# A fused embedding, attention and gated-attention kernel: two broadcast loads replaced by products with ones, and new issue orders on four engines

## The chip, the cores and the metric

The program runs on one core of a Trainium2 chip. The metric is the device time of one execution in microseconds (us); lower is better. A core has five engines that run their own instruction queues in order and meet only at semaphores: TensorE (PE, matrix products), VectorE (DVE), ScalarE (ACT), GpSimd (POOL) and SyncE (SP, which here only starts transfers). A change of the order inside one queue therefore changes what each engine waits for.

## The reference, cut to what matters

```python
# 16 sequences x 128 positions, C = 192 channels
h = layernorm(word_emb[ids] + type_emb[types] + pos_emb[pos]) * gamma + beta      # embedding
x = layernorm(h)                                                                  # first attention
q, k, v = split(x @ in_proj_weight.T + in_proj_bias)      # 12 heads of 16; attention over the 16 sequences
attn = softmax(normalize(q) @ normalize(k).T * exp(min(logit_scale, log 100)))    # per position, per head
h = h + (attn @ v * head_scale) @ out_w.T + out_b
h = h + gated_causal_attention(layernorm(h))              # second phase, 3 experts, untouched by the change
```

## The kernel before, in words

**First attention.** The 2048 rows are cut into T = 16 tiles of 128 rows: 8 positions times 16 sequences. A tile passes through a pipeline, and six to seven tiles are in it at once. In order, with the helper that issues each piece:

- rows: POOL gathers word rows (`gather`, L420) and later adds rows of a table position+type in DRAM to them by an indirect transfer with addition (`gather_pt`, L430). The table `pos_type` is made by DVE (L820) and stored by ACT's queue (L577). Tile 0 instead gathers three sets of rows that DVE adds (`first_rows`, L876 and L878).
- embedding norm: `embed_stats` (DVE), `rstd1` (POOL, L473 and L475), `centre` and `normalise` (DVE); second norm: `stats2` (DVE), `rstd2` (POOL), `normalise2` (DVE, L912 and L913, writes `xn`).
- `x_transpose` (PE, L1208), `copy_xt` (ACT), the q, k, v product `qkv_wide` (L1218) and `qkv_narrow` (L1223) into PSUM `psAC`, `copy_qk` and `copy_v` (ACT).
- head norms: `squares` (POOL, L509), `square_sums` (DVE, L919), `seed_norms` (ACT), then small DVE steps `norm_first`, `norm_square`, `norm_better` (L934), `norm_second` (L938, L941), `norm_square_again`, `norm_last`; `units` (DVE, L955); high and low halves in fp16 by `unit_hi` (ACT) and `unit_lo` (POOL, L514 and L515).
- for three groups g of four heads: `transposes` (PE, L1233, into one PSUM region of `psB`), `copy_qkt` (ACT, L627), `scores` (PE, L1244, into `psS`), `maxima` (DVE, L962). Then `max_transpose` (PE, L1249), `copy_max` (ACT), and for each g `scores_t` (PE, L1261 and L1262, into `psT`), `exps` (ACT, L637), `weighted` (PE, L1275, into `psD`).
- `copy_pv` (ACT), `back_transpose` (PE, L1282), `attn_out` (DVE, L967 and L970), `out_transpose` (PE, L1288), `copy_ot` (ACT), `project` (PE, L1298), `residual` (DVE, L977, writes `h1t`), and SP stores `h1t` into `hb`.

Each engine has one function `stages(s, b, on)` that lists these calls for step s, each with the tile s - d that it works on; `tiles` calls it for s = -1 to 22. So the order on an engine is written out by hand and is the same in every step; only calls whose tile exists are issued. No planner is involved. PSUM regions and two-deep buffers make an engine wait for the readers of the tile before.

**Weights.** `w_in` is centred: its last row is subtracted from all rows, so the last row is loaded spread over 128 partitions (`wl_f`, 288 KB), and `type_emb` is loaded spread too (`type_tab`, 192 KB), both on SP's queue. `centre_w` (DVE, L825 and L828) stands ahead of the tile steps on DVE. On POOL, `first_ahead` (two `gather_pt`, two `gather`) stands in step 0 between `rstd1(0)` and `rstd2(0)`. `keep_warm` on PE issues dummy products at the start. The second phase begins when all `h1t` rows are in `hb`, and is not touched.

Of the kernel before, what the change touches and what calls it, by code (L numbers as in the profile page):

```python
# [17 lines left out]
ALU = mybir.AluOpType  # L18
# [9 lines left out]
P = 128  # L28
# [6 lines left out]
def block_kernel(nc, word_ids, type_ids, pos_ids, word_emb, pos_emb, type_emb, gamma, beta,  # L35
# [29 lines left out]
    with ctx:  # L65
# [20 lines left out]
        type_tab = sb("type_tab", [P, 2, C])  # L86
# [16 lines left out]
        wl_f = sb("wl_f", [P, 2, QV])  # L103
# [78 lines left out]
        s_tb = sem("tables_added")  # L182
        s_wc = sem("w_in_centred")
# [156 lines left out]
        def tiles(stages):  # L340

            for s in range(-1, T + LAST + 1):
                stages(s, s % 2, lambda off: 0 <= s - off < T)
# [13 lines left out]
        def _(sp):  # L357
            sp.dma_start(ids_w[:], word_ids).then_inc(s_ids, 16)
            sp.dma_start(ids_p[:], pos_ids).then_inc(s_idx, 16)
            sp.dma_start(type_tab[:].rearrange("p a c -> p (a c)"),  # L360
                         type_emb.rearrange("a c -> (a c)").partition_broadcast(P)).then_inc(s_tabs, 16)
# [5 lines left out]
            sp.dma_start(wl_f[:].rearrange("p a n -> p (a n)"), w_in[C - 1, :].partition_broadcast(P)).then_inc(s_win, 16)  # L367
# [45 lines left out]
        def _(pool):  # L413
# [11 lines left out]
            def gather_pt(t):  # L425
                if t == 1:
# [6 lines left out]

            pool.wait_ge(s_ids, 16)
# [11 lines left out]
            pool.affine_select(out=own_pos[:], in_=own_pos[:], compare_op=ALU.is_ge, fill=0.0, base=L - 1,  # L446
                               pattern=[[L, NPOS]], channel_multiplier=-1).then_inc(s_own, 1)
# [71 lines left out]
            def stages(s, b, on):  # L519
                if s == 1:  # L520
                    mask_rows(0)
                if s == 2:
                    mask_rows(1)
                if on(0):
                    rstd1(s, b)
                if s == 0:
                    first_ahead()
                if s == T:
                    causal_mask()
                if on(1):  # L530
                    rows_ahead(s - 1, 1 - b)
                if on(0):
                    rstd2(s, b)
                if on(3):
                    unit_lo(s - 3, 1 - b)
                if s == T + 3:
                    clear_keys()
                if on(1):
# [966 lines left out]
```

## Time and profile before

| | us |
|---|---|
| median of three runs | 278.32 (277.84 to 279.41) |
| the profiled execution | 276.05 |
| its span, first to last instruction | 274.3 |
| first attention, to the last `residual` | 0 to 178.5 |
| second phase | 182.1 to 274.3 |

The profile names an instruction by engine and line, output and input. The engine whose idle time is near zero in a stretch sets the pace there; "idle before" names what ended a wait. The median lies 2.3 us above the profiled execution.

### The profile page before, as it was taken

The numbers are of one execution on the slowest core, as the hardware profiler recorded it, in microseconds if no ns is written. First come the engines' busy times: TensorE is split into PE (matmuls) and PEld (weight loads), VectorE is DVE, ScalarE is ACT, GpSimd is POOL, SyncE is SP. The second block draws the span as 40 slices with busy tenths as digits, with TensorE's granted clock in tenths as the row PEclk, the third lists the DMA queues.
The fourth block names the chain that finished last, engine by engine and source line by source line (L and its number), as shares of the span: only waits on it lengthen the run. The fifth ranks groups of instructions, "written<-read, shape, count | busy, mean of one in ns | idle before, by whom it ended". The sixth has DMA issues, their size and how long they took to land.

```text
span 274.3 us, 6580 instructions
## 1 busy us (share of the span) xinstructions
PE 217.0 (79%) x2211; PEld 154.0 (56%) x2211; DVE 197.3 (72%) x626; ACT 161.8 (59%) x461; POOL 118.8 (43%) x188
## 2 busy tenths in 40 slices
PE   5202856879888889888889888799798877999985
PEld 5101323445555556555556554547788866888874
DVE  7644477899999999999997764136567527778772
ACT  0100223687777777777778876204988894666650
POOL 5367589677677777676542135012332310000000
PEclk9955555799999999999999999799999999999999
DMA  4832011111212112211100000000000000011011
GB/s 98 260 55 50 0 29 32 15 33 29 45 29 45 29 33 45 45 30 32 20 12 17 18 14 21 24 18 0 2 0 1 2 1 2 0 41 48 30 61 57
DMA packets 11499, 9.09 MB, mean 33 GB/s; under 512 B 3142, under 2 KB 10922, under 8 KB 11466
## 3 DMA queue, kind: packets, MB, share of 16 engines
q0 software_dynamic: 3024, 3.25, 6.4%
q1 hardware_dynamic: 7450, 4.92, 6.2%
q10 hardware_dynamic: 992, 0.51, 0.9%
q8 instruction: 18, 0.29, 0.5%
q14 instruction: 15, 0.12, 0.2%
HBM read 5.32 MB, written 1.77 MB: 26 GB/s over the span
## 4 chain that ended last, share of the span: by engine, by line
DVE 33%; PE 27%; issue 15%; POOL 12%; ACT 6%; DMA 4%; SPq 1%; POOLq 0%; DVEq 0%; ACTq 0%
PE psT L1418 4%; DVE nwt_y L934 4%; DVE nmx L962 4%; POOL rs L475 4%; DVE xn L912 3%; DMA wl_f<-in_w_in 3%; POOL word L430 3%; DVE xn L913 2%; PE psT L1365 2%; PE psS L1388 2%; DVE ssq L919 2%; PE psD L1275 2%; PE psS L1298 2%; PE psT L1409 2%; PE psAC L1218 1%
## 5 line engine op out<-in xcount | busy, mean ns | idle before, releaser
L962 DVE TENSOR_REDUCE nmx<-psS 128x4 f16<-128x512 f32 x48 | 32.9, 686 | 8.8 <-PE psS L1244 7.7
L637 ACT ACTIVATE et<-psT 128x512 f32<-128x512 f32 x48 | 28.9, 603 | 8.4 <-PE psT L1262 7.9
L627 ACT ACTIVATE qkt<-psB 128x512 f16<-128x512 f16 x48 | 28.5, 595 | 4.5 <-PE psB L1233 3.6
L430 POOL DMA_INDIRECT word<-pos_type_d,ids_c x15 | 24.7, 1646 | 2.9 <-issue 2.9
L1218 PE MATMUL psAC<-wi_f,xt 128*128 128x288 f32 x64 | 23.4, 496 | 1.5 <-ACT xt L589 1.5
L1208 PE MATMUL psAC<-ident,xn 128*128 128x128 f32 x16 | 5.2, 323 | 20.2 <-DVE xn L913 19.4
L1233 PE MATMUL psB<-ident_h,qks 128*128 128x128 f16 x192 | 19.7, 227 | 1.6 <-POOL qks L515 1.6
L1275 PE MATMUL psD<-et,vaug 128*32 128x128 f32 x384 | 20.4, 285 | 0.3 <-ACT et L637 0.3
L473 POOL TENSOR_TENSOR ve<-mv,eps 128x1 f32<-128x1 f32 x32 | 7.2, 224 | 30.0 <-DVE mv L907 15.5
L475 POOL TENSOR_TENSOR rs<-ve,minus_half 128x1 f32<-128x1 f32 x32 | 18.1, 565 | 2.5
L1261 PE MATMUL psT<-nmt,mm_lhs 64*128 64x128 f16 x192 | 16.8, 220 | 2.4 <-ACT et L637 1.5
L420 POOL DMA_INDIRECT word<-in_word_emb,ids_w x16 | 16.5, 1033 | 4.3 <-issue 3.0
L912 DVE TENSOR_SCALAR xn<-h,mv,rs 128x128 f32<-128x128 f32 x16 | 8.9, 557 | 11.2 <-POOL rs L475 10.6
L1262 PE MATMUL psT<-qkt 48*128 48x128 f16 x192 | 16.6, 217 | 0.0
L622 ACT ACTIVATE qks<-unit 128x384 f16<-128x384 f32 x32 | 16.3, 516 | 0.5 <-DVE unit L955 0.5
L1244 PE MATMUL psS<-qkt 64*128 64x128 f16 x192 | 14.0, 223 | 2.8 <-DVE nmx L962 1.6
L1288 PE MATMUL psD<-ident,oa 128*128 128x128 f32 x32 | 7.1, 305 | 11.1 <-DVE oa L970 11.1
L1261 PEld LDWEIGHTS psT<-nmt,mm_lhs 64*128 64x128 f16 x192 | 8.9, 94 | 12.3 <-issue 11.1
L1218 PEld LDWEIGHTS psAC<-wi_f,xt 128*128 128x128 f32 x64 | 12.9, 225 | 5.1 <-ACT xt L589 2.7
L514 POOL TENSOR_TENSOR qks<-unit,qks 128x192 f16<-128x192 f32 x16 | 8.7, 542 | 16.4 <-ACT qks L622 16.4
L1233 PEld LDWEIGHTS psB<-ident_h,qks 128*128 128x128 f16 x192 | 11.2, 99 | 7.6 <-POOL qks L515 2.5
L1298 PE MATMUL psS<-wo_s,ot 128*128 128x192 f32 x64 | 14.8, 356 | 0.5 <-ACT ot L649 0.5
(216 smaller groups left out, 644.6 us busy)
## 6 DMA issues: line engine op xcount, KB each, us to landing
hb<-h1t SPq DMA_DIRECT2D x16, 96.0 KB
out<-sq SPq DMA_DIRECT2D x8, 192.0 KB, 2.0
wi_f<-in_w_in SPq DMA_DIRECT2D x1, 288.0 KB
wl_f<-in_w_in SPq DMA_DIRECT2D x1, 288.0 KB
word<-in_word_emb,ids_w POOLq DMA_INDIRECT x16, 2.8
word<-pos_type_d,ids_c POOLq DMA_INDIRECT x15, 3.5
type_tab<-in_type_emb SPq DMA_DIRECT2D x1, 192.0 KB, 4.9
pos_type_d<-pos_type ACTq DMA_DIRECT2D x1, 192.0 KB, 5.8
```

What stands on the lines that cost most here:

```text
L430: pool.indirect_dma_start(word[:, t, :], None, pos_type_d, bass.IndirectOffsetOnAxis(ids_c[:, t:t + 1].bitcast(U32), 0), compute_op=ALU.ad ...
L475: pool.tensor_tensor(rs[:], ve[:], minus_half[:, 0:1], ALU.pow).then_inc(s_own, 1)
L627: act.activation(qkt[b][:, g, :, :].rearrange("p a n -> p (a n)"), trb, ACT.Copy).then_inc(s_qkt, 1)
L637: act.activation(et[b][:, 2 * g:2 * g + 2, :, :].rearrange("q j p c -> q p j c"), psT[:, :, 0:2 * P].rearrange("q p (j c) -> q p j c", j=2 ...
L912: dve.tensor_scalar(xn[b][:, 0:P], h0[:, t, 0:P], mv2[b][:, 0:1], rs2[b][:, 0:1], ALU.subtract, ALU.mult)
L962: dve.tensor_reduce(dst, psS[:, :, 0:2 * P].rearrange("q p (j c) -> q p j c", j=2), AX.X, ALU.max, negate=True).then_inc(s_mx, 1)
L1218: pe.matmul(psAC[:, p, 0:QV], xt[b][:, 0, :], wi_f[:, p, :], start=True, stop=False, skip_group_check=True)
L1233: m = pe.transpose(trb[:, i * P:(i + 1) * P], qks[b][:, h0_:h0_ + 2, :].rearrange("p h x -> p (h x)"), ident_h[:])
L1261: pe.matmul(o, mm_lhs[r, 2 * g + j, :], nmt[b][r, :], start=True, stop=False)
L1262: m = pe.matmul(o, qkt[b][rs, g, 2 + j, :], qkt[b][rs, g, j, :], start=False, stop=True)
L1275: m = pe.matmul(pvt[SLOT * i:SLOT * (i + 1), g * P:(g + 1) * P], vaug[t % NV][:, HG * g + i, :], et[b][:, 2 * g + j, p, :], start=True, st ...
L1298: m = pe.matmul(psS[:, 0, 2 * P:2 * P + C], ot[b][:, c, :], wo_s[:, c, :], start=(c == 0), stop=(c == 1))
```

## The change

`wl_f` and `type_tab` are dropped. Their rows are loaded into one partition each (`wl_row`, `type_row`), and PE spreads them with products against a row of ones into `psAC` and `psB`, in between 20 and 40 of the 60 warming products. DVE reads the spread rows from PSUM. `centre_w` moves from ahead of the steps into DVE's step 1, after `early_setup`; `x_transpose(0)` waits for it. On POOL the constant `own_pos` is built ahead of the first gathers, and `rstd2(0)` stands ahead of `first_ahead`.

Every engine but SP has three orders now: `filling` for s = -1 to 5, `stages` for 6 to 15, `draining` for 16 to 23. `embed_stats` moves from step s + 1 to its own step and `rstd1` from its own to the step before, `normalise2` and `qkv` come one step later in the numbering. The DVE and PE orders of the middle are given whole, of the other lists what differs.

```diff
-            sp.dma_start(type_tab[:]..., type_emb...partition_broadcast(P)).then_inc(s_tabs, 16)
+            sp.dma_start(type_row[:], type_emb.rearrange("a c -> (a c)").unsqueeze(0)).then_inc(s_rows, 16)
+            sp.dma_start(wl_row[:], w_in[C - 1, :].unsqueeze(0)).then_inc(s_rows, 16)
-            sp.dma_start(wl_f[:]..., w_in[C - 1, :].partition_broadcast(P)).then_inc(s_win, 16)
...
+            dve.memset(one_row[:], 1.0).then_inc(s_orow, 1)
-                dve.tensor_tensor(pos_type[:], type_tab[:], pos_tab...)
+                dve.wait_ge(s_tsp, 1)
+                dve.tensor_tensor(pos_type[:], psB[:, 0:2 * C]..., pos_tab...)
...
             def centre_w():
+                dve.wait_ge(s_wsp, 1)
+                dve.tensor_tensor(wi_f[:], wi_f[:], psAC[:, :, 0:QV], ALU.subtract)
...
-            keep_warm(psT[:, 0, :], 60)
+            keep_warm(psT[:, 0, :], 20)
+            pe.wait_ge(s_rows, 32)
+            pe.matmul(psB[:, 0:2 * C], one_row[:], type_row[:], start=True, stop=True).then_inc(s_tsp, 1)
+            for p in range(2):
+                m = pe.matmul(psAC[:, p, 0:QV], one_row[:], wl_row[:, p * QV:(p + 1) * QV], start=True, stop=True)
+            m.then_inc(s_wsp, 1)
+            keep_warm(psT[:, 0, :], 40)
...
 # POOL: step 0 and the others (filling adds mask_rows in steps 2 and 3)
-    rstd1(s); first_ahead at s == 0; rows_ahead(s-1); rstd2(s); unit_lo(s-3); squares(s-1); word_ahead(s-1)
+    filling:  rows_ahead(s-1); unit_lo(s-3); rstd2(s); squares(s-1); word_ahead(s); first_ahead at s == 0; rstd1(s+1)
+    stages:   rows_ahead(s-1); unit_lo(s-3); squares(s-1); rstd2(s); word_ahead(s); rstd1(s+1)
 # DVE, middle
-    square_sums(s-2); maxima(s-4,0); centre(s); units(s-3); normalise(s); maxima(s-4,1); norm_first(s-2);
-    stats2(s); maxima(s-4,2); norm_square(s-2); normalise2(s); norm_better(s-2); norm_second(s-2);
-    attn_out(s-5); norm_square_again(s-2); residual(s-6); embed_stats(s+1); norm_last(s-2)
+    attn_out(s-6); embed_stats(s); norm_last(s-3); residual(s-7); square_sums(s-2); maxima(s-4,0);
+    normalise2(s-1); norm_first(s-2); maxima(s-4,1); norm_square(s-2); units(s-3); norm_better(s-2);
+    maxima(s-4,2); centre(s); norm_second(s-2); normalise(s); stats2(s); norm_square_again(s-2)
 # PE, middle
-    back_transpose(s-6); max_transpose(s-5); project(s-7); scores_t(s-5,0); transposes(s-4,0);
-    x_transpose(s-1); out_transpose(s-6); scores_t(s-5,1); scores(s-4,0); transposes(s-4,1);
-    weighted(s-5,0); scores_t(s-5,2); weighted(s-5,1); scores(s-4,1); transposes(s-4,2);
-    qkv_wide(s-1); weighted(s-5,2); scores(s-4,2); qkv_narrow(s-1)
+    weighted(s-6,2); scores(s-5,2); qkv_wide(s-2); max_transpose(s-5); qkv_narrow(s-2);
+    back_transpose(s-6); scores_t(s-5,0); transposes(s-4,0); project(s-7); out_transpose(s-6);
+    scores_t(s-5,1); scores(s-4,0); transposes(s-4,1); weighted(s-5,0); scores_t(s-5,2);
+    scores(s-4,1); transposes(s-4,2); x_transpose(s-1); weighted(s-5,1)
 # ACT, middle
+    seed_norms(s-2); exps(s-5,2); copy_qkt(s-4,2); copy_xt(s-1); copy_pv(s-5); unit_hi(s-3); copy_max(s-4);
+    copy_qk(s-1); exps(s-4,0); copy_v(s-1); copy_qkt(s-3,0); copy_ot(s-5); exps(s-4,1); copy_qkt(s-3,1)
```

## Rows read from the trace of the kernel before

**Rows 1.** Page, part 1: busy us, share of the span, instructions of each engine.

```profile
PE 217.0 (79%) x2211; PEld 154.0 (56%) x2211; DVE 197.3 (72%) x626; ACT 161.8 (59%) x461; POOL 118.8 (43%) x188
```

**Rows 2.** Busy time by stretch: us of each engine, granted clock, DMA share, GB/s.

```profile
75.00:83.16 8.16, 7.18 (x96) 4.51 (x92) 7.82 (x25) 6.27 (x17) 5.96 (x9) 1.00 0.19 38
...
35.00:45.00 10.00, 5.57 (x18) 2.61 (x16) 6.71 (x26) 3.47 (x9) 9.04 (x14) 0.50 0.19 30
```

**Rows 3.** Waits between 75 and 140 us: us in total, times, longest.

```profile
POOL ve L473 <- DVE mv L907: 10.1, 8, 2.8
...
PE psD L1288 <- DVE oa L970: 7.8, 8, 1.0
```

**Rows 4.** Timeline of single engines: start us, us, instruction, idle before.

```profile
108.26 0.57 DVE L912 TENSOR_SCALAR xn<-h,mv,rs 128x128 f32<-128x128 f32 x1
...
109.26 0.82 DVE L934 SCALAR_TENSOR_TENSOR nwt_y<-nwt_v,seed 128x24 f32<-128x24 f32 x1
...
110.35 0.22 DVE L967 RECIPROCAL rsum<-psD 128x12 f32<-128x12 f32 x1
...
108.20 0.54 POOL L514 TENSOR_TENSOR qks<-unit,qks 128x192 f16<-128x192 f32 x1
...
109.22 0.82 POOL L509 TENSOR_TENSOR sq<-qkf 128x384 f32<-128x384 f32 x1
...
111.02 0.44 PE L1288 MATMUL psD<-ident,oa 128*128 128x128 f32 x2 [0.98 <-DVE oa L970]
...
155.51 0.18 DVE L934 SCALAR_TENSOR_TENSOR nwt_y<-nwt_v,seed 128x24 f32<-128x24 f32 x1
```

**Rows 5.** Groups of instructions: busy us, mean ns of one, idle before and its releasers.

```profile
L962 DVE TENSOR_REDUCE nmx<-psS 128x4 f16<-128x512 f32 x48 | 32.9, 686 | 8.8 <-PE psS L1244 7.7
L637 ACT ACTIVATE et<-psT 128x512 f32<-128x512 f32 x48 | 28.9, 603 | 8.4 <-PE psT L1262 7.9
L627 ACT ACTIVATE qkt<-psB 128x512 f16<-128x512 f16 x48 | 28.5, 595 | 4.5 <-PE psB L1233 3.6
L430 POOL DMA_INDIRECT word<-pos_type_d,ids_c x15 | 24.7, 1646 | 2.9 <-issue 2.9
L1218 PE MATMUL psAC<-wi_f,xt 128*128 128x288 f32 x64 | 23.4, 496 | 1.5 <-ACT xt L589 1.5
...
L420 POOL DMA_INDIRECT word<-in_word_emb,ids_w x16 | 16.5, 1033 | 4.3 <-issue 3.0 <-DMA ids_w<-in_word_ids 1.3
```

**Rows 6.** Timeline of the start.

```profile
8.64 0.39 ACTq L577 DMA_DIRECT2D pos_type_d<-pos_type  x1
...
12.26 0.76 DVE L825 TENSOR_TENSOR wi_f<-wi_f,wl_f 128x576 f32<-128x576 f32 x1 [2.48 <-DMA wl_f<-in_w_in]
...
13.90 0.36 DVE L876 TENSOR_TENSOR word<-word,pos 128x192 f32<-128x192 f32 x1
...
16.60 1.78 POOL L430 DMA_INDIRECT word<-pos_type_d,ids_c  x1 [0.19 <-issue]
...
23.76 0.35 DVE L912 TENSOR_SCALAR xn<-h,mv,rs 128x128 f32<-128x128 f32 x1 [6.28 <-POOL rs L475]
```

**Rows 7.** Page, part 6: a transfer, its KB, and us from issue to landing.

```profile
pos_type_d<-pos_type ACTq DMA_DIRECT2D x1, 192.0 KB, 5.8
```

**Rows 8.** Timeline of the last `weighted` of tiles 1, 12, 13, 15, and of the last `residual`.

```profile
65.93 0.43 PE L1275 MATMUL psD<-et,vaug 128*32 128x128 f32 x8
...
153.61 0.43 PE L1275 MATMUL psD<-et,vaug 128*32 128x128 f32 x8
...
160.14 0.43 PE L1275 MATMUL psD<-et,vaug 128*32 128x128 f32 x8
...
172.91 0.43 PE L1275 MATMUL psD<-et,vaug 128*32 128x128 f32 x8 [0.33 <-ACT et L637]
...
178.15 0.36 DVE L977 TENSOR_TENSOR h1t<-psS,h 128x192 f32<-128x192 f32 x1 [1.68 <-PE psS L1298]
```

**Rows 9.** Page, part 2: granted TensorE clock in 40 slices, tenths of full.

```profile
PEclk9955555799999999999999999799999999999999
```

More of the change, by code:

```diff
@@ L338, in steps, with tiles @@
                 stages(s, s % 2, lambda off: 0 <= s - off < n)
-        def tiles(stages):
-            for s in range(-1, T + LAST + 1):
+        def tiles(stages, first, end):
+            for s in range(first, end):
                 stages(s, s % 2, lambda off: 0 <= s - off < T)
@@ L979, in _, with filling @@
             dve.wait_ge(s_misc, 16 * 3)
-            def stages(s, b, on):
+            def filling(s, b, on):
+                if s == 1:
+                    early_setup()
+                if on(3):
+                    norm_last(s - 3, 1 - b)
+                if s == 1:
+                    centre_w()
+                if on(3):
+                    units(s - 3, 1 - b)
+                if on(6):
+                    attn_out(s - 6, b)
+                if on(1):
+                    normalise2(s - 1, 1 - b)
+                if on(0):
+                    embed_stats(s, b)
+                if on(4):
+                    maxima(s - 4, b, 0)
+                if on(2):
+                    square_sums(s - 2, b)
+                if on(0):
+                    centre(s, b)
+                if on(4):
+                    maxima(s - 4, b, 1)
+                if s == 4:
+                    mask_sums()
+                if on(2):
+                    norm_first(s - 2, b)
+                if on(0):
+                    normalise(s, b)
+                if on(2):
+                    norm_square(s - 2, b)
+                if on(4):
+                    maxima(s - 4, b, 2)
+                if s == 4:
+                    scale_wo()
+                if on(2):
+                    norm_better(s - 2, b)
+                if on(0):
+                    stats2(s, b)
+                if on(2):
+                    norm_second(s - 2, b)
+                if s == -1:
+                    first_rows()
+                if on(7):
+                    residual(s - 7, 1 - b)
+                if on(2):
+                    norm_square_again(s - 2, b)
+            def stages(s, b, on):
+                if on(6):
+                    attn_out(s - 6, b)
+                if on(0):
+                    embed_stats(s, b)
+                if on(3):
+                    norm_last(s - 3, 1 - b)
+                if on(7):
+                    residual(s - 7, 1 - b)
                 if on(2):
@@ L1299, in project, with filling @@
                 m.then_inc(s_pr, 1)
-            def stages(s, b, on):
+            def filling(s, b, on):
                 if on(6):
-                    back_transpose(s - 6, b)
+                    weighted(s - 6, b, 2)
+                if on(2):
+                    qkv_wide(s - 2, b)
+                if on(5):
+                    scores(s - 5, 1 - b, 2)
+                if on(2):
+                    qkv_narrow(s - 2, b)
                 if on(5):
```

368 lines of the change are left out of this document (274 added, 94 removed).

## The prediction

> **What bounds the kernel now.** I read the page's shares first: PE is busy 79% and DVE 72% of the span [rows 1], so neither is the bound everywhere, and the stages must be taken apart. The change touches only what ends with the last residual at 178.15 us [rows 8]; the second phase I take over unchanged. The first attention has three parts.
>
> *Middle.* The busy table by stretch shows one period of the pipeline as 8.16 us: DVE is busy 7.82 of it and its rows follow one another without a named wait, PE is busy 7.18, ACT 6.27, POOL 5.96 [rows 2]. The table of waits says what PE lacks: out_transpose waits for DVE's attn_out, 0.98 us at a time [rows 3, 4]. So DVE's queue sets the pace, and PE is only one microsecond behind it. The reader is to see two things in the timeline [rows 4]. DVE's work is in part waiting in disguise: norm_better (L934) takes 0.82 us while POOL's squares run from 109.22 to 110.04, and 0.18 us where nothing runs beside it; normalise2 takes 0.57 us beside unit_lo, 0.35 us alone [rows 4, 6]. That is 0.64 + 2 x 0.22 = 1.1 us of DVE's 8.16 that is spent behind POOL. And attn_out stands behind these held instructions at 110.35, so PE inherits them.
>
> *Start.* The timeline shows DVE idle 2.48 us for the transfer of wl_f, then centre_w, and only then first_rows at 13.90. rstd1(0) follows, but rstd2(0) is queued behind the four transfers of first_ahead, which begin at 16.60, and so tile 0 is normalised at 23.76 after an idle of 6.28 us [rows 6]. After that POOL is 90% busy while PE runs at half clock, 35 to 45 us [rows 2]; the granted clock comes back to full only in the eighth slice [rows 9].
>
> *Drain.* From weighted(15,2) at 172.91 to the end is 5.2 us, and the steps between tiles 12 and 13 take 6.53 us [rows 8]: a chain over several engines, none full.
>
> **The change part by part.** My measure is the start of weighted(t,2), the last product of tile t that reads the exponentials: before, tile 1 at 65.93, and with ten periods of 8.16 tile 11 at 147.5, tile 15 at 172.91 [rows 8].
>
> *Spread rows.* Three products of one row of ones, 384 and twice 288 columns. The trace has no such product; the nearest row is the q, k, v product of 288 columns, 496 ns each of two passes [rows 5], so about 2 x 0.66 + 4 x 0.5 = 3.3 us at the worst (half clock) and 0 at best, on a PE that has nothing to do before tile 0. DVE's pos_type comes at 8 us in any case, and the two rows are small transfers near the head of SP's queue. Cost 0; if the rows landed late, pos_type and its store would slip with it, up to 2 us for tile 1. 480 KB of transfers go, and centre_w no longer waits for them.
>
> *Start of tile 0.* Without centre_w ahead of it, first_rows can start when DVE has finished its constants near 9.8 us, if its gathers are there. The trace hides when they land, no later than 13.9. On POOL own_pos goes ahead of them into the 1.3 us in which the first gather waited for its indices [rows 5], so they are issued as early as before. I take 10, a gain of 3.9; at the other end the gain is 0. Then I follow the old durations: stats, rstd1, normalise, stats2, with rstd2 now directly behind them, at 14.4; meanwhile early_setup and centre_w (1.7 us) run on DVE until 15.7; normalise2(0) at 15.7 against 23.76. So 8.1 us: 3.9 from first_rows, 6.3 from the idle behind first_ahead, less 1.7 for centre_w and 0.4 of setup.
>
> *Filling.* What comes first is not yet what arrives. gather_pt(1) waits for the table, stored by 8.64 + 5.8 = 14.4 [rows 6, 7], 2.2 us earlier than its 16.60 of now. first_ahead then holds POOL to 21, and rstd1(1) is behind it. Walking POOL's queue with 1.65 + 0.2 for a gather_pt, 1.03 + 0.2 for a gather [rows 5], 1.1 for unit_lo, 0.82 for squares [rows 4], 0.8 for each rstd and 1.8 for a mask_rows, I get normalise2 of tile 1 at 24, tile 2 at 32, 3 at 39, 4 at 47.5, 5 at 55, and weighted(0,2) near 51, weighted(1,2) near 58. POOL sets this walk: 7 us a step, 8.7 in the two steps with mask_rows. Against 65.93 that is a gain of 8. I take 7, since a walk has no unforeseen wait; the ends are 2 and 10.
>
> *Middle.* I lay out one period from weighted(s-6,2) at 0. PE needs 7.18 us of its own. Where does it wait? max2 can begin 0.33 us after scores(s-5,2) at 0.4, takes 0.69 [rows 5], max_transpose is due at 1.5 and stands behind qkv_wide, which ends at 1.7: 0.2 to spare. back_transpose at 2.4 gives attn_out at 3.0, done 3.6; out_transpose stands at 4.1 to 4.3: 0.5 to spare, where before there was a wait of 0.98. transposes(s-4,0) at 3.1 needs unit_lo, done at 2.9: 0.2 to spare. copy_qkt and exps (about 0.6 each [rows 5]) lie between neighbours in PE's list with 0 to 0.3 to spare. squares are done at 3.9, square_sums starts at 4.7; normalise2 runs from 6.0 and its xn is used at 6.8. DVE without the 1.1 us of holds needs 7.1, POOL 6.4 with its issue gaps. So three engines fit in a period of about 7.2, and PE becomes the bound. With several margins at 0.2 I do not believe in none being missed and take 7.45; the ends are 7.2 and 8.2 (DVE keeps its holds). Ten periods (tile 1 to tile 11): 10 x (8.16 - 7.45) = 7.1 us.
>
> Here a row and a rule must be weighed. The rows show which DVE instructions are held: L912 and L934 beside POOL's tensor work, while the maxima and the reciprocal, which read PSUM, keep their length, and the gathers hold nobody [rows 4, 5]. The Trainium skill (page SBUF — State Buffer, section Who interferes with whom) says that a DVE instruction with two SBUF inputs, or in a two-port mode, contends with a GpSimd instruction that reads SBUF, and that the later one blocks fully. By that rule the new order does not abolish the hold: unit_lo now runs beside norm_second and normalise, which has two SBUF inputs. The trace agrees on L912 and L934.
>
> In my walk unit_lo falls from 1.8 to 2.9, beside normalise, stats2 and norm_square_again, ahead of attn_out, which has 0.5 to spare; a hold of 0.5 there is swallowed. That is why I take the lower end for the holds: the sum by the rows alone stays at 7.1 for the middle; with the holds in full and no cover it would be 10 x 0.1 = 1, the second rival.
>
> *Drain.* The qkv product of tile 15 (1.2 + 0.7 us) now comes after weighted(11,2), before it came ahead of it; the other steps are bound by the same chain copy_qkt, scores, maxima, max_transpose, scores_t, and I find 6.5 for them against 6.53 [rows 8]. So -0.6 us. w2_setup one step earlier and causal_mask, clear_keys one call later in POOL's list are beside idle time.
>
> **Sum.** 7 + 7.1 - 0.6 = 13.5 us. On the profiled execution: 276.05 - 13.5 = 262.6. The median of the runs is 2.27 above it, so 278.3 - 13.5 = 264.8.
>
> **The rivals.**
>
> 1. *The start arrives late (15%).* POOL's queue is as full as before in the filling steps, and POOL was already 90% busy there [rows 2]; if PE's clock also stays at half until the ninth or tenth slice [rows 9], only 1 us of the start survives. For it: the clock came back only after four slices of dense work. Against it: the chain is shorter by the idle 6.28 us. 278.3 - 7.1 - 1 + 0.6 = 270.8.
> 2. *The middle stays DVE's (18%).* The holds move to other instructions, or a margin of 0.2 is missed by 0.5: period 8.0 to 8.1. Then 7 + 1 - 0.6 = 7.4, time 270.9. For it: unit_lo and squares still overlap something on DVE. Against it: the stretch where they fall has slack.
> 3. *All margins hold (14%).* Period 7.2, start 9: 9 + 9.6 - 0.6 = 18, time 260.3. For it: PE's 7.18.
> 4. *A new wait in the middle (6%), slower.* square_sums now stands ahead of maxima(s-4,0) in the same step in which PE makes that tile's q and k; before, squares were ready 1.8 us ahead of square_sums, now I find 0.8, and they stand on POOL behind unit_lo. Each us that squares are late beyond that delays the maxima, the next scores and the next unit_hi, which feeds unit_lo again. It decides from a period of 8.8: then ten periods cost 6.4 and with the drain eat the 7 of the start; at 9.0 it is 280.3. Against it: POOL has 0.7 us free in every period.
> 5. The spread rows or centre_w hold up the first tile so that the start brings nothing and the middle little (2%): about no change.
>
> **How the numbers follow.** The forecast, 261 to 268, has 45%; its own working is the sum above. 45 + 15 + 18 + 14 + 6 + 2 = 100. About 0.5%, 1.4 us, is what a measurement can tell from no change. The range reaches from rival 3, 260, through the rivals at 271, to 272.5. Faster: 45 + 15 + 18 + 14, less a little for the upper tail of rivals 1 and 2, 0.90. Within 0.5%: 0.04. Slower: 0.06.
>
> **What would show it.** Right: first_rows near 10 us, normalise2(0) before 17; the middle period below 7.7 with PE busy 7.18 of it and the wait of L1288 on L970 gone; L934 back to about 0.2 us; the half clock ending one slice or more earlier; tile 1's last weighted near 59. Wrong: POOL rows in 25 to 50 us without idle and the same spacing of L912 as before (rival 1); L898 or L938 grown to 0.8 us and DVE without idle in the middle (rival 2); DVE idle ahead of L919 waiting on L509 (rival 4). A last residual later than 172 us would put the forecast out.

## The result and the profile after

| | before | after |
|---|---|---|
| median, us | 278.08 (275.80 to 279.41, 4 runs) | 263.68 (263.28 to 264.35, 4 runs) |
| ratio | | 0.949, 95% interval 0.943 to 0.956 |
| the profiled execution | 276.05 | 264.35 |
| its span | 274.3 | 262.6 |
| last `residual` starts | 178.15 | 166.41 |
| from there to the end of the span | 96.15 | 96.19 |

The kernel is 14.4 us faster by the medians. By the two profiled executions it is 11.7 us, all of it ahead of the last residual; the second phase has not changed. The two figures differ because the profiled execution of before lies near the bottom of its runs and that of after at the top of its own. All terms below are taken from the traces, so they have to add up to 11.7; the other 2.7 us lie in executions that left no trace and are not explained here.

The first view of the changed kernel is the page: busy us, share of the span and instructions of each engine, and the granted clock in 40 slices, to be held against [rows 1, 9].

```profile
PE 223.0 (85%) x2217; PEld 159.0 (61%) x2217; DVE 191.6 (73%) x627; ACT 164.1 (62%) x461; POOL 123.2 (47%) x188
...
PEclk9967557799999999999999799999999999999999
```

PE is busier in a shorter span; DVE has lost 5.7 us of busy time although it does the same work, which is the first sign that part of its work was waiting. Each slice of the clock is 6.57 us (before 6.86). The last slice at half clock ends at 39 us, where it ended at 48; two slices at 0.7 follow, and full clock begins at 53 against 55.

The table by stretch of the changed kernel: length, busy us of PE, PEld, DVE, ACT, POOL with their instructions, granted clock, DMA share, GB/s.

```profile
25.00:35.00 10.00, 5.05 (x13) 2.38 (x13) 8.44 (x25) 1.94 (x6) 9.03 (x15) 0.51 0.13 21
35.00:45.00 10.00, 7.97 (x40) 4.26 (x40) 8.72 (x25) 4.92 (x12) 9.13 (x15) 0.67 0.15 30
60.00:67.30 7.30, 7.24 (x96) 4.63 (x92) 7.12 (x25) 7.14 (x17) 5.74 (x9) 1.00 0.16 28
60.00:125.00 65.00, 64.40 (x810) 41.21 (x802) 61.41 (x213) 57.18 (x134) 52.69 (x78) 1.00 0.20 37
```

Where [rows 2] showed a period of 8.16 us with DVE nearly full and PE at 7.18, PE is now busy 7.24 of 7.30, and 64.40 of 65.00 over nine periods. In the filling POOL is 90% busy from 25 to 45 us. Before, it was so only from 35 to 45 [rows 2]; from 25 to 35 it was 58% busy.

The start, in the timeline (start us, us, instruction, idle before), answers to [rows 6]:

```profile
5.30 1.64 PE L1379 MATMUL psB<-type_row,one_row 1*128 1x384 f32 x2
...
6.75 2.12 PE L1381 MATMUL psAC<-wl_row,one_row 1*128 1x288 f32 x4
...
10.90 0.36 DVE L974 TENSOR_TENSOR word<-word,pos 128x192 f32<-128x192 f32 x1 [1.38 <-DMA type<-in_type_emb,ids_t]
...
15.57 1.63 POOL L434 DMA_INDIRECT word<-pos_type_d,ids_c  x1 [0.17 <-issue]
16.08 0.59 DVE L1010 TENSOR_SCALAR xn<-h,mv,rs 128x128 f32<-128x128 f32 x1
```

`first_rows` moved from 13.90 to 10.90 and `normalise2(0)` from 23.76 to 16.08. The idle of 6.28 us ahead of it is gone. The spread products run from 5.3 to 8.9 on a PE that has nothing else to do.

One period of the middle, DVE, POOL and PE, answers to [rows 4]:

```profile
104.66 0.17 DVE L1032 SCALAR_TENSOR_TENSOR nwt_y<-nwt_v,seed 128x24 f32<-128x24 f32 x1
...
106.02 0.75 POOL L519 TENSOR_TENSOR qks<-unit,qks 128x192 f16<-128x192 f32 x1 [0.48 <-ACT qks L657]
...
106.89 0.43 DVE L1043 SCALAR_TENSOR_TENSOR nwt_v<-nwt_q,nwt_y 128x24 f32<-128x24 f32 x1
...
107.29 0.83 POOL L514 TENSOR_TENSOR sq<-qkf 128x384 f32<-128x384 f32 x1
107.50 0.36 DVE L1068 TENSOR_TENSOR oa<-psD,rsum 128x192 f32<-128x192 f32 x1
...
108.37 0.38 PE L1472 MATMUL psD<-ident,oa 128*128 128x128 f32 x2
```

`norm_better` takes 0.17 us where it took 0.82. `attn_out` is done at 107.86 and PE's `out_transpose` starts at 108.37 with no wait behind it: the 0.98 us of [rows 3, 4] have gone. The hold has not been abolished. `norm_square_again` (L1043) takes 0.43 us, and POOL's first `unit_lo` 0.75, with 795 ns in the mean over all 16 tiles against 542 in the trace of before, so this hold is new; but in the middle both stand where there is slack.

The last weighted product of tiles 1 and 11, and the end, answer to [rows 8]:

```profile
59.82 0.65 PE L1459 MATMUL psD<-et,vaug 128*32 128x128 f32 x16
...
133.83 0.43 PE L1459 MATMUL psD<-et,vaug 128*32 128x128 f32 x8
...
166.41 0.36 DVE L1075 TENSOR_TENSOR h1t<-psS,h 128x192 f32<-128x192 f32 x1 [1.53 <-PE psS L1482]
```

The first row holds two groups of eight, and the second of them, `weighted(1,2)`, starts at 60.06; it was 65.93. That is 5.9 us for start and filling. The ten periods took 147.51 - 65.93 = 81.6 us and take 133.83 - 60.06 = 73.8: 7.8 us. From `weighted(11,2)` to the last residual it was 30.6 and is 32.6 us: 1.9 lost. 5.9 + 7.8 - 1.9 = 11.8, the 11.7 but for rounding.

### The profile page after: what moved, and what is told of

It is laid out like the page before. It is cut to its first block, busy times and chain, and to the rows that moved or that the text cites. A ratio compares the mean times of both kernels' runs of the same rounds, so it can differ in the third digit from the quotient of the medians.

```text
span 262.6 us, 6596 instructions
## 1 busy us (share of the span) xinstructions
PE 223.0 (85%) x2217; PEld 159.0 (61%) x2217; DVE 191.6 (73%) x627; ACT 164.1 (62%) x461; POOL 123.2 (47%) x188
## 3 DMA queue, kind: packets, MB, share of 16 engines
q1 hardware_dynamic: 7166, 4.43, 6.0%
## 4 chain that ended last, share of the span: by engine, by line
POOL 37%; PE 26%; issue 15%; DVE 10%; ACT 6%; DMA 4%; POOLq 1%; DVEq 0%; ACTq 0%
POOL word L434 8%; POOL rs L480 7%; POOL word L424 5%; POOL qks L519 4%; POOL sq L514 4%; PE psT L1678 4%; POOL qks L520 3%; PE psT L1625 2%; POOL ve L478 2%; PE psS L1482 2%; PE psS L1648 2%; DMA type<-in_type_emb,ids_t 2%; PE psB L1417 2%; PE psT L1669 2%; PE psD L1459 1%
## 5 line engine op out<-in xcount | busy, mean ns | idle before, releaser
L519 POOL TENSOR_TENSOR qks<-unit,qks 128x192 f16<-128x192 f32 x16 | 12.7, 795 | 26.7 <-ACT qks L657 26.7
L1402 PE MATMUL psAC<-wi_f,xt 128*128 128x288 f32 x64 | 24.0, 506 | 1.4 <-ACT xt L624 1.4
L1459 PE MATMUL psD<-et,vaug 128*32 128x128 f32 x384 | 17.8, 284 | 0.6 <-ACT et L672 0.3
L629 ACT ACTIVATE qkf<-psAC 128x384 f32<-128x384 f32 x16 | 7.8, 490 | 13.9 <-PE psAC L1407 13.9
L583 POOL TENSOR_TENSOR p_rw<-p_rl,wg_b 128x192 f32<-128x192 f32 x8 | 4.8, 596 | 24.0 <-ACT p_rl L818 24.0
L1372 PE MATMUL psT<-keep_in,ident_h 128*128 128x128 f16 (+1 forms) x90 | 12.6, 320 | 3.1 <-DVE ident_b L893 3.1
L657 ACT ACTIVATE qks<-unit 128x384 f16<-128x384 f32 x32 | 14.8, 514 | 0.0
```

The lines of the kernel that those rows point to most:

```text
L519: pool.tensor_tensor(qks[b][:, 0:H, D:2 * D], u[:, 0:H, :], qks[b][:, 0:H, 0:D], ALU.subtract).then_inc(s_ul, 1)
L1402: pe.matmul(psAC[:, p, 0:QV], xt[b][:, 0, :], wi_f[:, p, :], start=True, stop=False, skip_group_check=True)
L1459: m = pe.matmul(pvt[SLOT * i:SLOT * (i + 1), g * P:(g + 1) * P], vaug[t % NV][:, HG * g + i, :], et[b][:, 2 * g + j, p, :], start=True, st ...
```

## The experiments

Each was run beside the kernel before on one chip, but not all on the same one (e1 to e4, e5 to e8 and e9 to e12 are three groups), so medians of different groups are compared by their ratios to before. The table puts what their traces show of the residual (`h1t`) side by side: its start for tile 0, the mean period from tile 0 to 9, the time from tile 9 to 15, and the start of the last one.

| kernel | h1t(0) | period | 9 to 15 | last | median us | ratio (95%) |
|---|---|---|---|---|---|---|
| before | 70.17 | 8.16 | 34.52 | 178.15 | 278.08 | |
| after | 64.58 | 7.35 | 35.66 | 166.41 | 263.68 | 0.949 (0.943 to 0.956) |
| e1 new start, old orders | 65.44 | 8.17 | 34.51 | 173.47 | 273.38 | 0.988 (0.979 to 0.997) |
| e2 old start, new orders | 68.48 | 7.30 | 34.30 | 168.51 | 266.48 | 0.963 (0.954 to 0.972) |
| e3 before, no squares | 67.94 | 7.74 | 35.09 | 172.71 | 271.30 | 0.981 (0.968 to 0.994) |
| e4 after, no squares | 62.17 | 7.29 | 34.21 | 162.00 | 260.54 | 0.942 (0.930 to 0.954) |
| e5 before, half project | 70.96 | 8.16 | 33.06 | 177.50 | 276.69 | 0.995 (0.990 to 1.000) |
| e6 after, half project | 65.14 | 7.22 | 35.26 | 165.34 | 262.97 | 0.949 (0.939 to 0.958) |
| e7 after, one order | 68.43 | 7.36 | 35.75 | 170.40 | 267.43 | 0.965 (0.959 to 0.970) |
| e8 after, w2 later | 64.26 | 7.35 | 33.67 | 164.07 | 262.86 | 0.950 (0.944 to 0.956) |
| e9 before, rstd2 first | 69.04 | 8.16 | 35.08 | 177.53 | 276.68 | 0.997 (0.992 to 1.001) |
| e10 after, again | 66.51 | 7.32 | 35.63 | 168.06 | 263.67 | 0.950 (0.944 to 0.957) |
| e11 w2 later, masks early | 63.63 | 7.33 | 33.67 | 163.30 | 262.22 | 0.948 (0.942 to 0.954) |
| e12 e11 and warm PE | 64.65 | 7.29 | 33.67 | 163.97 | 262.26 | 0.947 (0.941 to 0.953) |

The four columns of times come from one profiled execution each. After and e10 are the same kernel, and their periods agree within 0.03 us, but tile 0's residual is 1.9 us apart: in the profiled execution of e10, the slowest of its six, the granted clock is 0.50 from 20 to 56 us, in after it is 0.66 from 20 to 48 and 0.93 from 52 to 56. Differences of a microsecond in the column h1t(0) are therefore not worth much by themselves.

**The two halves of the change.** e1 takes the new loads, spread products and places of the start (`own_pos` ahead of the gathers, `centre_w` in step 0, `rstd2(0)` ahead of `first_ahead`) with the old step orders; e2 takes the new orders, in which `rstd2(0)` also stands ahead of `first_ahead`, with the old loads, `centre_w` ahead of the steps and the gathers first.

```diff
 e1, against before (shortened)
-    sp.dma_start(type_tab ... partition_broadcast(P)), sp.dma_start(wl_f ... partition_broadcast(P))
+    the rows, one_row and the three products of after
-            centre_w()                     # ahead of the steps
+                if s == 0:
+                    centre_w()             # ahead of normalise2
-    own_pos behind the gathers; rstd1; first_ahead at s == 0; rows_ahead; rstd2
+    own_pos ahead of the gathers; rstd1; rows_ahead; rstd2; first_ahead at s == 0
 e2, against after (in words)
-    the rows, one_row and the three products; centre_w in step 1; own_pos ahead of the gathers
+    both partition_broadcast loads; centre_w ahead of the steps; the gathers ahead of own_pos
```

> The kernel before with the new start alone: spread rows by products, own_pos ahead of the gathers, centre_w between stats2(0) and normalise2(0), rstd2(0) ahead of first_ahead; all step orders of the middle and the drain as before. My theory (the changed kernel's gain is 5 to 7 us of start and filling, 8 us of middle, a little lost in the drain): normalise2(0) at 16 us instead of 23.8, but tile 1 still behind first_ahead and POOL's queue, so 3 to 5 us faster, 273 to 275; the middle period stays 8.16. Rival (the start is worth nothing without the new filling orders, because POOL's queue sets the tiles from the second on): 277 to 279. Rival (the start is worth nearly all): 268 or less.

> The changed kernel with the old loads: type_tab and wl_f spread by transfers, centre_w ahead of the steps, own_pos behind the gathers; all orders new, rstd2(0) still ahead of first_ahead. My theory: first_rows goes back from 10.9 to 13.9 us and everything behind it on POOL with it, 3 us: 266 to 267. Rival (the start is not on the path; POOL's later queue absorbs it): 264, no change against the changed kernel. The other rival: the spread transfers cost more than their 3 us because they also slow the gathers: above 268.

e1 gains 4.7 us at tile 0's residual and keeps 8.17 a period; its PE still waits for `attn_out`, 7.9 us in eight times. e2 gains 1.7 us at tile 0 and has the whole middle, 7.30. Both medians, 273.38 and 266.48, lie in the expected ranges. For e2 this is in part luck: against after it is 3.9 us late at tile 0 and 3.5 at tile 9, where I had expected 3, but only 2.1 at the last residual, since its drain is 1.4 us shorter (below, in the step that went wrong). So the middle belongs to the orders alone and most of the start to the loads and their places. The two starts, 4.7 and 1.7, give together only 5.6; both contain the move of `rstd2(0)`, which e9 takes alone.

**What held DVE.** e3 and e4 replace the squares on POOL by filling the same buffer with a constant, so POOL's instruction only writes and is shorter; the head norms of q and k are then of that constant.

```diff
-                pool.tensor_tensor(sq[b][:], qkf[b][:], qkf[b][:], ALU.mult).then_inc(s_sq, 1)
+                pool.memset(sq[b][:], 1.0).then_inc(s_sq, 1)
```

> The kernel before with POOL's squares replaced by a memset of the same tile, so the head norms are wrong and the product is left out. If DVE sets the middle period and L934 is held behind POOL's read of SBUF: L934 falls from 0.82 to about 0.2 us, the period from 8.16 to 7.5 to 7.6, and the run gains 6 to 8 us (270 to 272). Rival (L934 is long for its own reason, or DVE is not the bound): L934 stays 0.8 or the period stays 8.16, 278.

> The changed kernel with the same replacement (head norms wrong, product left out). If PE is the bound of its middle: the period stays 7.3 to 7.4; only the filling, where POOL has no idle time, gains about 0.5 us a step over five steps, 261 to 262.5. Rival (DVE or POOL still sets the period of the middle): period 7.1 or less and 257 to 260.

Before gains 0.42 us a period over tiles 0 to 9 (0.33 in the steady part, 7.83) where I had expected 0.65 to go; after gains only 0.06. The medians, 271.30 and 260.54, are in the range expected for e3 and 0.5 us below the one for e4, two executions each. The timeline of e3 shows why it is not more:

```profile
104.67 0.54 POOL L514 TENSOR_TENSOR qks<-unit,qks 128x192 f16<-128x192 f32 x1
104.73 0.57 DVE L912 TENSOR_SCALAR xn<-h,mv,rs 128x128 f32<-128x128 f32 x1
105.18 0.54 POOL L515 TENSOR_TENSOR qks<-unit,qks 128x192 f16<-128x192 f32 x1
105.22 0.94 DVE L913 TENSOR_SCALAR xn<-h,mv,rs 128x126 f32<-128x126 f32 x1
105.67 0.41 POOL L509 MEMSET sq<- 128x384 f32 x1
105.73 0.43 DVE L934 SCALAR_TENSOR_TENSOR nwt_y<-nwt_v,seed 128x24 f32<-128x24 f32 x1
```

The instruction of before that lies between those of [rows 4]:

```profile
108.75 0.59 DVE L913 TENSOR_SCALAR xn<-h,mv,rs 128x126 f32<-128x126 f32 x1
```

The three DVE instructions run from 104.73 to 106.16 and POOL's three from 104.67 to 106.08. Before they ran from 108.26 to 110.08 and from 108.20 to 110.04. In both, each DVE instruction ends 0.04 to 0.09 us behind a POOL instruction, and the last one with the last of POOL. The run of POOL is 0.4 us shorter with the constant, and so is DVE's. So L934 shrinks from 0.82 to 0.43, while L913 before it grows from 0.59 to 0.94: it was held by `unit_lo` alone and is now held to the end of the write that follows as well. L934 ends together with it, so whether the write holds L934 too can't be read here. My 0.65 had assumed that DVE is free once the squares do not read; it is free when POOL's run is over. In after, where the run stands beside slack, the same edit does next to nothing in the middle. It shortens the filling, by 2.4 us at tile 0's residual, of which 0.6 is there already at `normalise2(0)` (15.51 against 16.08), ahead of the first squares. The rest says that POOL's queue sets that stretch. Of the 4.4 us at the last residual another 1.4 come in the drain, where the clock did not fall as it did in after (below). So the hold is real and was on the path before, and the change's order has taken it off.

**Who bounds the middle.** e5 and e6 leave out the second of the two products of `project`, so the last 64 channels and the bias are missing from the attention's projection.

```diff
-                for c in range(2):
-                    m = pe.matmul(psS[...], ot[b][:, c, :], wo_s[:, c, :], start=(c == 0), stop=(c == 1))
+                for c in range(1):
+                    m = pe.matmul(psS[...], ot[b][:, c, :], wo_s[:, c, :], start=True, stop=True)
```

> The kernel before without the second of the two products of project (the last 64 channels and the bias of the output projection are left out): PE has 0.4 us less work in each period. If DVE sets the period before, it stays 8.16 us and the time stays within 1 us of 278. Rival (PE was the bound already, its 0.98 us of idle only an accident of the order): the period falls by 0.4 us, 274.

> The changed kernel with the same product left out. If PE is the bound of its middle, the period falls from 7.37 by 0.3 to 0.4 us to about 7.0 and the run by 3.5 to 5 us (259 to 260.5). Rival (a loop over DVE, ACT and POOL of nearly the same length takes over at once): the period stays above 7.25, 262 or more.

The waits of PE in e5 (75 to 140 us) and, in the fence after it, those in e6 (60 to 125 us): us in total, times, longest.

```profile
PE psD L1288 <- DVE oa L970: 8.6, 8, 1.1
```

```profile
PEld psS L1428 <- ACT qkt L662: 6.8, 26, 0.7
```

Less work for PE moves nothing in the middle of before: the period stays 8.16 and the wait for `attn_out` stays, a little longer than the 7.8 of [rows 3]. That excludes PE as the bound there. The 1.1 us by which the median of e5 is lower (ratio 0.990 to 1.000) fit the drain, where the time from tile 9 to 15 is 1.5 us shorter. In after the period falls from 7.35 to 7.22. I had expected about 7.0 and 259 to 260.5 us; 262.97, in two executions, is in the range of the rival, whose condition, a period above 7.25, is missed by 0.03. PE is busy 38.48 of the 40 us from 85 on, where it was 39.66. That is 6.95 us a period against 7.29, so 0.34 us of work has gone, of which 0.13 is won and the rest returns as waiting for `copy_qkt` (6.8 us, against 4.0 in the trace of after over the same stretch). So PE is the bound of after's middle, but by 0.13 us only: a second one takes over below it. That this is the chain `transposes`, `copy_qkt`, `scores` is read from the waits and not tested.

**The orders of filling and draining.** e7 uses the middle's order for all steps on POOL, DVE, ACT and PE, and keeps the singular calls (`first_rows`, `centre_w`, `mask_rows`, `w2_setup` and the like) in their steps.

```diff
-            tiles(filling, -1, 6)
-            tiles(stages, 6, T)
-            tiles(draining, T, T + LAST + 2)
+            tiles(stages, -1, T + LAST + 2)
```

> The changed kernel with the order of its middle on every engine for all steps -1 to 23; the single pieces (mask rows, mask sums, output weights, w2_lo) stand at the same steps. My theory: the three lists matter little; in the filling normalise2(s-1) now stands behind embed_stats(s), which waits for gathered rows, so tile 0 is normalised only after tile 1's rows have landed, 20 us instead of 16, which costs 1 to 4 us; the drain is unchanged within 1 us: 265 to 268. Rival (the separate lists are what makes the gain): 272 or more. Rival (they are worth nothing): 263 to 264.5.

The timeline of e7 at the start:

```profile
20.22 0.36 DVE L990 BATCH_NORM_STATS2 st<-word 128x6 f32<-128x192 f32 x1 [4.43 <-DMA word<-pos_type_d,ids_c]
...
20.72 0.32 DVE L1016 TENSOR_SCALAR xn<-h,mv,rs 128x128 f32<-128x128 f32 x1
```

In the middle's order `embed_stats(1)` stands ahead of `normalise2(0)`, and it waits 4.43 us for tile 1's gather. Tile 0 is normalised at 20.72 instead of 16.08, and at its residual 3.9 us are lost. The median, 267.43, is in the expected range. The period is the same, and from tile 9 on nothing is lost (35.75 against 35.66). By the ratios the filling's own order is worth 1.6%, about 4 us; the draining's own order nothing that shows.

**The step that went wrong in the drain.** The changed kernel's timeline there, all engines:

```profile
142.17 1.41 DVE L968 TENSOR_TENSOR w_lo<-w_f,w_hi 128x1216 fp32r<-128x1216 f32 x1
142.58 1.41 POOL L519 TENSOR_TENSOR qks<-unit,qks 128x192 f16<-128x192 f32 x1 [3.82 <-ACT qks L657]
...
144.55 0.50 PE L1417 MATMUL psB<-ident_h,qks 128*128 128x128 f16 x4 [1.23 <-POOL qks L520]
...
146.48 0.36 DVE L1075 TENSOR_TENSOR h1t<-psS,h 128x192 f32<-128x192 f32 x1 [1.83 <-PE psS L1482]
```

`w2_setup` holds one long DVE instruction with two SBUF inputs. POOL's `unit_lo` begins 0.41 us behind it and takes 1.41 us instead of 0.54: it ends when it would have if it had started at 143.45, and `w_lo` ends at 143.58. PE's transposes wait 1.23 us for it, and the step from tile 10's residual to tile 11's is 8.45 us (5.98 before). The granted clock also falls in this step; it is 0.57 from 144.5 to 148.5 us. e8 puts `w2_setup` two steps later.

```diff
-                if s == T + 1:
+                if s == T + 3:
                     w2_setup()
```

> The changed kernel with w2_setup on DVE moved from step 17 to step 19. In the trace of the changed kernel w2_lo (1.41 us, two SBUF inputs) starts 0.4 us before unit_lo of tile 14, which then takes 1.41 instead of 0.54 us; PE waits 1.23 us for it, its clock falls to half and that step takes 8.45 us instead of the 6.5 of the kernel before. If this hold is the cause: the step goes to 6.5 to 6.9 and the time falls by 1.5 to 2 us, to 261.7 to 262.3. Rival (the wait is only passed on to max_transpose and out_transpose): 0 to 0.5 us gained.

```profile
142.23 0.55 POOL L519 TENSOR_TENSOR qks<-unit,qks 128x192 f16<-128x192 f32 x1 [3.83 <-ACT qks L657]
...
143.34 0.40 PE L1417 MATMUL psB<-ident_h,qks 128*128 128x128 f16 x4 [0.38 <-POOL qks L520]
...
144.49 0.36 DVE L1075 TENSOR_TENSOR h1t<-psS,h 128x192 f32<-128x192 f32 x1 [1.16 <-PE psS L1482]
```

`unit_lo` is back at 0.55, the wait at 0.38, the step at 6.81, and 2.0 of the 2.3 us by which the last residual is earlier are won behind tile 9. But the hold is the smaller part of these 2.0 us. e2 and e4 have the same `w_lo`, the same `unit_lo` of 1.41 and the same wait of 1.24, and their clock does not fall. `project`, the product behind the wait, in after and, in the second fence, in e2:

```profile
144.84 1.59 PE L1482 MATMUL psS<-wo_s,ot 128*128 128x192 f32 x4
```

```profile
148.01 0.40 PE L1406 MATMUL psB<-ident_h,qks 128*128 128x128 f16 x4 [1.24 <-POOL qks L520]
148.24 0.87 PE L1471 MATMUL psS<-wo_s,ot 128*128 128x192 f32 x4
```

Their step is 7.66 and 7.57 us, and tile 9 to 15 takes 34.30 and 34.21, against 35.66 in after and 33.67 in e8. So about 0.6 us are the hold's and 1.4 come with the clock at half. It fell in after, e6, e7 and e10 and not in e2 and e4, behind the same wait; what decides it no run shows.

The ratios to before, 0.950 and 0.949, do not show the gain, and the median of 262.86 misses the 261.7 to 262.3 that I had expected. The second phase of e8's profiled execution is 0.5 us longer than that of after; it has a lower granted clock in two slices. So the mechanism is shown in the trace, its worth in the total time is not.

**How much of the start was `rstd2` behind `first_ahead`.** e9 moves only that in the kernel before.

```diff
-                if s == 0:
-                    first_ahead()          # ahead of rows_ahead and rstd2
...
                 if on(0):
                     rstd2(s, b)
+                if s == 0:
+                    first_ahead()
```

> The kernel before with one call moved: rstd2(0) ahead of first_ahead on POOL; spread transfers, centre_w and all other orders as before. My theory (the idle 6.28 us of DVE is the larger part of tile 0's gain, but tile 1 stays behind first_ahead): normalise2(0) at 17.5 to 18.5 us instead of 23.8, and of that 1 to 2 us arrives at the end: 276 to 277. Rival (the first tile's latency does not matter at all, since POOL's transfers set the second): no change, 278. Rival (nearly all of the 4.2 us of the new start in the old orders is this call): 274.

Tile 0 is normalised at 18.39, 5.4 us earlier, but its residual is only 1.1 us earlier and the last one 0.6. The medians differ by 1.2, as expected, though the interval of the ratio, 0.992 to 1.001, includes no gain at all. What is taken from tile 0 is put on the gathers of tile 1, whose `normalise2` moves from 28.31 to 29.30. The large idle of [rows 6] was worth a fifth of its size at most, and that fifth is no larger than the differences between executions of one kernel.

**Toward a better version.** e10 runs the changed kernel again beside e11 and e12. e11 is e8 with both `mask_rows` ahead of POOL's steps, where POOL waits for tile 0's statistics; e12 adds 28 and 16 warming products to PE in steps 2 and 3. The cut shows the part that e8 does not have.

```diff
             pool.wait_ge(s_zero, 3)
+            mask_rows(0)
+            mask_rows(1)
...
-                if s == 2:
-                    mask_rows(0)
-                if s == 3:
-                    mask_rows(1)
 e12 also, on PE
+                if s in (2, 3):
+                    keep_warm(psT[:, 0, :], 28 if s == 2 else 16)
```

> The changed kernel itself, for comparison with the next two on the same chip: 263.7, between 263 and 264.5.

> The changed kernel with w2_setup at step 19 as in the run before and, in addition, both mask_rows on POOL moved from steps 2 and 3 into its idle time behind the first gathers (9.1 to 12.4 us in the changed kernel's trace). If POOL's queue sets the filling: rstd1(0) is 0.3 us later, but 1.8 us go from each of two full steps; tile 2 and 3 are normalised 1.5 and 3 us earlier and the time is 259.5 to 260.5. Rival (tile 0's chain through the head norms, or PE at half clock, takes over in the filling): 1 us gained at most against w2_setup alone, 261.5 to 262.5.

> The same with 28 and 16 warming products behind qkv_narrow in PE's steps 2 and 3, where PE waits for DVE. If the half clock between 17 and 50 us costs time, the clock returns one or two slices earlier and tiles 2 to 4 run their products in half the time: 0.5 to 1.5 us faster than without. Rival (POOL sets the filling whatever the clock): the same time within 0.5 us, or a little slower where the warming products delay x_transpose.

e10 has a median of 263.67 (261.90 to 265.94), ratio 0.950 (0.944 to 0.957): the first result again. e11 has 262.22, short of the 259.5 to 260.5 that I had expected and in the range of its rival. The two `mask_rows` had taken 2.8 and 1.8 us in the steps; early they take 3.9 (8.99 to 12.84), and tile 0's `normalise2` is 0.6 us later for it. Later POOL waits:

```profile
46.88 0.19 POOL L478 TENSOR_TENSOR ve<-mv,eps 128x1 f32<-128x1 f32 x1 [2.19 <-DVE mv L1003]
```

`normalise2` of tiles 2 to 5 comes 1.3, 0.95, 1.1 and 0.9 us earlier than in after, and tile 0's residual 0.95. More than half of what was freed is thus not on the way to tile 0's residual; part of it is idle time of POOL behind DVE. e12 asks whether PE's half clock was behind that. The `qkv` product of tile 1 in e12 and, in the second fence, in e11:

```profile
27.23 1.24 PE L1400 MATMUL psAC<-wi_f,xt 128*128 128x288 f32 x4 [0.47 <-ACT xt L622]
```

```profile
27.46 2.29 PE L1400 MATMUL psAC<-wi_f,xt 128*128 128x288 f32 x4 [0.47 <-ACT xt L622]
```

The warm products brought it to nearly half its length, and `normalise2` of tiles 3 and 4 is 0.3 us earlier than in e11 (38.48 and 47.50 against 38.80 and 47.83). So up to there the clock is worth 0.3 us, and POOL's queue sets the steps. But tile 0's residual is at 64.65, 1.0 later than in e11. The loss lies behind tile 4's `normalise2`, at the `qkv` product of tile 4, which PE's list has directly ahead of tile 0's `back_transpose`. In e12 and, in the second fence, in e11:

```profile
52.13 2.29 PE L1400 MATMUL psAC<-wi_f,xt 128*128 128x288 f32 x4
...
55.72 0.57 PE L1464 MATMUL psD<-ident,pvs 128*128 128x128 f32 x3
```

```profile
52.54 1.24 PE L1400 MATMUL psAC<-wi_f,xt 128*128 128x288 f32 x4
...
54.45 0.55 PE L1464 MATMUL psD<-ident,pvs 128*128 128x128 f32 x3
```

The granted clock from 52 to 56 us is 0.52 in e12 and 0.98 in e11, and `back_transpose` comes 1.3 us later. e10 shows the same against after: up to tile 4's `normalise2` it is 0.3 to 0.5 us ahead, then this product takes 2.29 against 1.24, and tile 0's residual is 1.9 us behind. So the clock is hardly on the path from 25 to 48 us, and it is from 50 to 56, where half clock costs 1.3 us in e12 and 2.3 in e10. How it could be kept up there no run shows. e8 has half clock in four slices, against two in after, but is back at full by 54 us, and its residual of tile 0, 64.26, is no later than the 64.58 of after.

```profile
PEclk9965555799999999999999999999999988999999
```

The medians of e11 and e12 are 1.4 us below e10's on the same chip, 1.2 without e10's slowest execution, with intervals of the ratios that overlap. e12's is the same as e11's, as its rival had it. No version here is clearly better than the changed kernel.

## Why the prediction was right, and where it was not

- **Total.** Forecast 264.8, measured 263.7. That it is this close is partly luck: on the profiled execution the sum said 262.6 and the trace gives 264.35, since I had 13.5 us and 11.7 came. The 2.27 us that I added for the place of the profiled execution among its runs made up for it, as the one of after does not lie low among its runs but is the longest of them.
- **What bounds the kernel.** Right. DVE set the pace in the middle: taking work from PE changed nothing there (e5), in after it changes something (e6), and a shorter run of POOL beside it made DVE's period shorter (e3).
- **Spread rows at 0.** Right as a cost: they run on a PE with nothing else to do and are done at 8.9. Their size was not: 3.6 us from the first to the last (1.64 and 2.12, overlapping), at a granted clock of 1.00, where I had 3.3 as the worst case at half clock.
- **Start, 7 forecast, 5.9 measured.** `first_rows` came at 10.90 and not at 10, because tile 0's type gather landed last (a wait of 1.38). `normalise2` came at 16.08, 24.51, 32.55, 39.75, 48.91 and 58.74 against a walk of 15.7, 24, 32, 39, 47.5 and 55. The walk of POOL's queue is within 1 us to tile 3 and 1.4 short at tile 4. Its terms that were too small are the held ones, as the trace of after shows in this pair:

```profile
45.71 1.12 POOL L519 TENSOR_TENSOR qks<-unit,qks 128x192 f16<-128x192 f32 x1
46.23 1.12 POOL L520 TENSOR_TENSOR qks<-unit,qks 128x192 f16<-128x192 f32 x1
```

`unit_lo` takes 1.64 us there (45.71 to 47.35), and the same at 36.99, where I had put 1.1, and the first `mask_rows` takes 2.8 (28.93 to 31.70) where I had 1.8: 2.1 us in all. The sum equals the 2 us by which `weighted(1,2)` came later than my 58, but no run took these holds away, and the walk was only 1.4 late at tile 4, so the match is not proof. I had read the hold as DVE's burden only, and the walk was of POOL's queue alone: PE's clock behind tile 4, which e12 shows to be on the path there, had no term in the sum. Tile 5's `normalise2` at 58.74 is another matter: its step is the first in the middle's order, where it stands behind `attn_out(0)` (56.52) and `square_sums` (57.46).
- **Middle, 7.1 forecast, 7.8 measured.** Period 7.38 against my 7.45. The mechanism was right: the order takes the held instructions from in front of `attn_out`. That the holds move and are swallowed is seen at L1043 and L519. The Trainium skill (page SBUF — State Buffer, section Who interferes with whom) would have the later of two such instructions block fully; the trace agrees, from DVE's side in [rows 4] and from POOL's in the drain, 1.41 against 0.54 us. The held instruction ends 0.04 to 0.09 us behind the other in [rows 4], so it is not its whole own length that comes on top.
- **Drain, -0.6 forecast, -1.9 measured.** The step that failed is the sentence that `w2_setup` one step earlier stands beside idle time. The same slip as in the filling: I looked only at DVE. The instruction holds POOL, at that moment the first link of the chain to PE. Without it, in e8, `weighted(11,2)` to the last residual takes 30.60 us, as before (30.64), so the 0.6 that I had put for tile 15's `qkv` did not come either. By e2 and e4 about 0.6 of the 2.0 us are the hold and 1.4 the fall of the clock, for which I had no term.
- **Rivals.** 1 (start late) was half true: POOL stayed 90% busy between 25 and 45 us, but tile 0's residual came 5.6 us earlier, not 1 (3.7 in the execution of e10). 2 (holds stay with DVE) is excluded by the period and by e4. 3 (all margins hold) is nearest in the middle: PE at 7.24 of 7.30 missed hardly any margin, and the mean period is 0.18 above its 7.2. 4 is excluded: DVE has no wait for squares ahead of `square_sums` among those of 60 to 125 us, and POOL has the slack. 5 is excluded by `first_rows` at 10.90 and by the gain.
- **The signs that I had named** came: `first_rows` near 10 within a microsecond, `normalise2(0)` before 17, period below 7.7, the wait of `out_transpose` gone, `norm_better` at 0.17, the last residual before 172. Tile 1's last `weighted`, for which I had said 59, came at 60.06. The last slice at half clock ends one slice earlier, though full clock comes only 2 us earlier. (I had read full clock in [rows 9] from the eighth slice on; the eighth is at 0.7 and the ninth is the first full one.)

What stays open: whether e11's 1.2 to 1.4 us are real; which DVE instruction holds POOL in each case of the filling, which no experiment took apart; and why the clock falls behind `w_lo` and comes back late in the filling in some executions and not in others.

## What to carry to other kernels

When an engine has no idle time but its instructions vary in length for equal shapes, part of its busy time is waiting; the gain is in moving such instructions away from in front of what the next engine waits for, and need not abolish the hold. A long setup instruction that fits an idle stretch of its own engine can still hold another engine that is on the chain there: look at both ends before it is moved. Before the whole loss is put down to the hold, look for a trace that has the same hold and another clock. And an idle of 6 us ahead of the first tile is worth what the queue behind it leaves of it, here a fifth at most: follow the moved work to the next tile before it is counted.

## What the runs showed of the hardware

- A POOL instruction that only writes (0.41 us, e3), directly behind `unit_lo`, held DVE's `xn` instruction (L913), which has one tensor input and scalars, to 0.94 us; beside `unit_lo` alone it takes 0.59, undisturbed 0.34.
- A hold goes both ways and adds up: POOL's pair of 0.54 us each took 1.64 us in the filling and its hold behind `w_lo` was 0.87 us, the same in after, e2 and e4.
- Held DVE instructions end 0.04 to 0.09 us behind the end of a POOL instruction, so a column of such ends is the sign by which a hold is told from work.
- Products with one row of ones take 1.64 us for 384 columns in two passes and 2.12 us for twice 288 columns in four, between 5 and 9 us of the changed kernel, at a granted clock of 1.00.
- A fall of the granted clock from 1.00 to 0.57 over 4 us of the drain (after, 144.5 to 148.5) made `project` 1.59 us where it is 0.87 at full clock (e2, e8), and came behind a wait of PE of 1.23 us; behind the same wait of 1.24 us in e2 and e4 it did not come.
- In e11 the granted clock is recorded as full from 25 to 45 us, while the four products of 288 columns take 2.29 us there as they do at half clock, and 1.24 in e12 where it is recorded as 1.00 over this product and 0.83 from 25 to 35 us. Record and durations disagree in e11, and the durations, which the starts of the next products bear out (2.2 us later in e11, 1.2 in e12), decide.
